# A wait between two halves of the token scatters in a mixture-of-experts routing stage

## Chip, cores and metric

The kernel runs on one core of one Trainium2 chip. The metric is the device time of one execution in microseconds (us); lower is better. Engines are named as in the profile: PE (TensorE, with PEld for its weight loads), DVE (VectorE), ACT (ScalarE), POOL (GpSimd) and SP (SyncE, which here only issues DMAs). A name ending in q is the engine's instruction queue.

## The reference, cut to what matters

Eight batches of 256 image rows and 512 text rows, 256 wide, go through one layer: a state-space tokenizer that makes the image rows, attention, and a mixture of eight experts with two chosen for each token.

```python
h = tok_ref(..., x, 256)                      # image rows, (8, 256, 256)
h = concatenate([h, txt], axis=1)             # (8, 768, 256)
h = h + attn_ref(layernorm(h), Wq, Wk, Wv, Wo)
h = h + ffn_ref(layernorm(h), Wr, br, W1, b1, W2, b2)

# ffn_ref, for the 8 * 768 = 6144 tokens xf
logits = xf @ Wr + br
topk_w, topk_idx = top_k(logits, 2); topk_w = softmax(topk_w)
out = sum over the two chosen experts e of  topk_w * (relu(xf @ W1[e] + b1[e]) @ W2[e] + b2[e])
```

## The kernel before, in words

Four blocks run one after the other, each ended by all engines together: `vandermonde` (the tokenizer), `attention`, `route` and `experts`; a short sum and store of the output follows. All data are float32.

`route` (from L827) is where the change lies. It works on one batch of 768 tokens at a time, as TT = 6 tiles of 128 tokens. Its loop is written once for each engine: batch 0, a hardware loop over pairs of batches (1 and 2, 3 and 4, 5 and 6), batch 7, then a drain. The steps of batch b, with the lines that the prediction speaks of:

- PE, `project`: for each of the six tiles, eight matmuls of the attention output with Wo into one of three PSUM buffers (L955; the trace has two records for each matmul, so 16 for a tile, 96 for a batch). A buffer is free again when DVE has added it, `h1_ready`.
- DVE, `add`: adds the PSUM tile to the residual h1 (L1049) once `oT_free` says that PE is done with that tile, and takes the statistics of the tile before (L1052).
- DVE, `norm`: layer norm of the batch, written to one of two buffers of xn (L1074). It waits for `xn_free`, that is until the scatters which read this buffer two batches earlier have landed.
- PE, `turn`: transposes xn of the *previous* batch (L963). It stands between tiles 2 and 3 of the projections of the current batch, so there is one turn in each round of the loop. ACT copies the result out of PSUM.
- PE, `logits` of the previous batch (L971), behind tile 3; its end is told by `lg_done`.
- DVE, `choose` for the previous batch, behind `add` of tile 3: waits for `lg_done`, adds the bias (L1081), finds the two best experts and the mask of the chosen. The adds of tiles 4 and 5 stand behind it in DVE's order.
- PE, `counts` of the previous batch (L978, L979), behind tile 5, from the mask.
- DVE, `place` for the previous batch, behind `norm` of the current one: the row in the sorted token list for each token and choice, written to idx (L1120), told by `idx_ready`.
- POOL: waits for `idx_ready`, then issues 12 indirect DMAs (six tiles, two choices, L944), each of which scatters 128 rows of 264 numbers to `xs_d` in DRAM. Then it waits until all 12 have landed (16 counts of `scattered` each) and frees the buffer of xn. So the scatters of batch b run beside the projections of batch b + 2.
- SP loads the attention output of batch b + 1 when the projections of batch b - 1 are done, and the experts' weights; ACT loads the residual and stores h1.

In the drain only `turn`, `choose` and `place` of batch 7 are left; then DVE makes the table of tiles for the experts (`tile_table`, L1157 to L1178), SP stores eight blocks of padding rows (L916) behind the table, waits for them (L917) and last for all scatters (L920). The block then ends and `experts` loads the sorted rows.

POOL's loop before:

```python
hold(pool, idx_ready, k * 2 + q + 2)
for t in range(TT):
    for e in range(TOPK):
        pool.indirect_dma_start(out=xs_d, ..., in_=xn[:, q, t, :], ...).then_inc(scattered[q], 16)
pool.wait_ge(scattered[q], k * (TT * TOPK * 16) + TT * TOPK * 16)
pool.nop().then_inc(xn_free, 1)
```

`hold` (L47) is a wait followed by a nop of its own.

Of the kernel before, what the change touches and what calls it, by code (L numbers as in the profile page):

```python
# [23 lines left out]
TT = SEQ // P  # L24
# [3 lines left out]
NE, FF, TOPK = 8, 512, 2  # L28
# [18 lines left out]
def hold(eng, sem, value):  # L47

    eng.wait_ge(sem, value)
    eng.nop(nofuse=True)  # L50
# [776 lines left out]
def route(nc, sem, io, ident, img_d, oT_d, xs_d, acc_d, h1, run, base, exp_i, src_i, tail_i, held_by, wo, wr, br, weights, weights_in):  # L827
# [8 lines left out]
    with ExitStack() as ctx:  # L836
# [36 lines left out]
        norm_dve, pick_dve, place_dve = sem("r_norm_dve"), sem("r_pick_dve"), sem("r_place_dve")  # L873
        scattered = [sem(f"r_scattered{q}") for q in range(2)]
        TURN_AT, LOGITS_AT = 2, 3
        NORM, PICK, PLACE = 2 * TT + 4, 2 * TT + 4, TT + 7

        def loop(iteration, drain, eng):
# [11 lines left out]
        with nc.Block() as block:  # L890
            @block.sync
            def _(sp):
                oT_b = oT_d.rearrange("(b g) p h s -> b p g h s", g=KV)
                sp.dma_start(wo[:], io["Wo"].rearrange("(k p) n -> p k n", p=P)).then_inc(wo_in, 16)
                sp.nop().then_inc(oT_free, 3)

                def load(b, q):
                    for half in range(2):
                        tok = slice(SEQ // 2 * half, SEQ // 2 * (half + 1))
                        for g in range(KV):  # L900
                            sp.dma_start(oT[:, q, g, :, tok], oT_b[b][:, g, :, tok]).then_inc(oT_in[2 * q + half], 16)

                assert NE == NB
                load(0, 0)
                for b in range(NB):
                    if b + 1 < NB:
                        sp.wait_ge(oT_free, b * TT + 3)
                        load(b + 1, (b + 1) % 2)
                    sp.dma_start(b1[:, b], io["b1"][b].rearrange("(c p) -> p c", p=P), allow_slow_non_contiguous=True).then_inc(weights_in, 16)
                    sp.dma_start(w2[:, b], io["W2"][b].rearrange("(c p) f -> p c f", p=P)).then_inc(weights_in, 16)  # L910
                    sp.dma_start(b2[:, b], io["b2"][b].unsqueeze(0).to_broadcast([P, D])).then_inc(weights_in, 16)
                sp.wait_ge(weights_in, 3 * NE * 16)
                sp.wait_ge(table_ready, 1)
                for x in range(NE):
                    row = sp.value_load(tail_i[0:1, x:x + 1], min_val=x * STRIDE, max_val=x * STRIDE + TOK)
                    sp.dma_start(xs_d[bass.ds(row, P), :], pads[:]).then_inc(zeroed, 16)  # L916
                sp.wait_ge(zeroed, 16 * NE)  # L917
                sp.wait_ge(h_stored, 16 * NB)
                for q in range(2):
                    sp.wait_ge(scattered[q], NB // 2 * TT * TOPK * 16)  # L920

            @block.gpsimd
            def _(pool):

                pool.memset(ones[:], 1.0).then_inc(const, 1)
                pool.wait_ge(const, 1)
                pool.affine_select(out=below[:], in_=ones[:], compare_op=ALU.is_gt, fill=0.0, base=0,
                                   pattern=[[1, P]], channel_multiplier=-1).then_inc(const, 1)
                pool.iota(eight[:], [[1, NE]], base=0, channel_multiplier=0, allow_small_or_imprecise_dtypes=True).then_inc(const, 1)
                pool.iota(base[:], [[STRIDE, NE]], base=0, channel_multiplier=0, allow_small_or_imprecise_dtypes=True).then_inc(const, 1)  # L930
                pool.iota(tile_no[:], [[1, NT]], base=0, channel_multiplier=0, allow_small_or_imprecise_dtypes=True).then_inc(const, 1)
                pool.memset(pads[:], 0.0).then_inc(const, 1)
                pool.memset(xn[:, :, :, D + 5:DX], 0.0).then_inc(const, 1)
                pool.iota(tok_i[:], [[SEQ, NB], [P, TT]], base=0, channel_multiplier=1).then_inc(const, 1)
                pool.wait_ge(const, 6)
                pool.memset(pads[:, D + 1:D + 1 + TOPK], -2.0).then_inc(const, 1)
                pool.iota(pads[:, D:D + 1].bitcast(I32), [[0, 1]], base=TOK, channel_multiplier=1).then_inc(const, 1)
                pool.nop().then_inc(xn_free, 2)
                with pool.Fori(0, NB // 2) as k:
                    for q in range(2):  # L940
                        hold(pool, idx_ready, k * 2 + q + 2)
                        for t in range(TT):
                            for e in range(TOPK):
                                pool.indirect_dma_start(out=xs_d, out_offset=bass.IndirectOffsetOnAxis(ap=idx[:, q, e, t:t + 1], axis=0),  # L944
                                                        in_=xn[:, q, t, :], in_offset=None).then_inc(scattered[q], 16)
                        pool.wait_ge(scattered[q], k * (TT * TOPK * 16) + TT * TOPK * 16)
                        pool.nop().then_inc(xn_free, 1)

            @block.tensor
# [418 lines left out]
def program(nc, x, txt, log_dt, inv_A_real, A_imag, B_ri, Wq, Wk, Wv, Wo, Wr, br, W1, b1, W2, b2, rotary, out):  # L1368
# [7 lines left out]
    with ExitStack() as ctx:  # L1376
# [21 lines left out]
        with ExitStack() as held:  # L1398
            def weight(name, shape):
                return held.enter_context(nc.sbuf_tensor(name, shape, F32))  # L1400

            weights = (weight("ew2", [P, NE, FC, D]), weight("eb1", [P, NE, FC]), weight("eb2", [P, NE, D]))
            route(nc, sem, io, ident, img_d, oT_d, xs_d, acc_d, h1, run, base, exp_i, src_i, tail_i, held_by, wo, wr, br, weights, sem("weights_in"))
            experts(nc, sem, io, ident, xs_d, acc_d, acc2_d, exp_i, src_i, held_by, weights)
# [60 lines left out]
```

## Time and profile before

| | us |
|---|---|
| three timed runs | 2412.58, 2404.11, 2404.76 |
| their median | 2404.76 |
| the profiled execution | 2416.94 |
| span of the profiled execution (first to last instruction) | 2414.8 |

The profiled execution is a fourth run; its own time is 12.2 us above the median of the three. The profile gives a span's times from the first instruction. Busy time is what an engine spent in instructions; idle time before an instruction is put down to what ended it. "issue" means that the profile shows nothing that the engine waited for; "remote" that a semaphore released it which the profile can't put down to an instruction or DMA of this core. Matmul ends are modelled. A DMA issued by POOL shows as POOL's own time for issuing it, not as the transfer.

### The profile page before, as it was taken

Reading aid. Unit: us, or ns where it says so; the run is one execution under the profiler, and the core shown is the slowest. Engines: PE = TensorE matmul, PEld = TensorE weight load, DVE = VectorE, ACT = ScalarE, POOL = GpSimd, SP = SyncE. Lnnn points to the kernel's source line nnn. Section 1 sums busy time; section 2 is a strip of 40 time slices with the busy share of each in tenths; the row PEclk is TensorE's granted clock in tenths of the full one; section 3 lists DMA queues with packets and bytes.
Section 4 is the critical chain, followed back from the end, with each engine's and each line's share of the span. In section 5 each row is a group of like instructions: output and inputs, shape, how many; then the busy total and the mean of one; then the engine's idle time right before and its main releaser. Section 6 shows DMA issues by size and latency. Waiting matters only on the chain. (4 is left out here: it accounts for less than half of the span.)

```text
span 2414.8 us, 58770 instructions
## 1 busy us (share of the span) xinstructions
PE 2084.1 (86%) x21124; PEld 1261.9 (52%) x21125; DVE 1778.0 (74%) x3227; ACT 1074.1 (44%) x2468; POOL 900.0 (37%) x857
## 2 busy tenths in 40 slices
PE   0437999999999999999999999976989649999990
PEld 0423444444444444444444444434877549999990
DVE  8518999999999999999999999990434434444442
ACT  2015556555656556565565665550111114444430
POOL 1051444444444344354354353210133334444440
PEclk9987999999999999999999999998988779999995
DMA  4123444444544544544544544525767258888888
GB/s 152 32 72 88 125 120 113 129 116 113 132 114 113 135 111 113 135 110 113 139 110 109 129 116 113 123 67 186 229 209 243 80 167 209 212 211 215 211 179 317
DMA packets 194675, 344.64 MB, mean 143 GB/s; under 512 B 48417, under 2 KB 127777, under 8 KB 194465
## 3 DMA queue, kind: packets, MB, share of 16 engines
q1 hardware_dynamic: 159904, 289.96, 43.4%
q0 software_dynamic: 20736, 32.91, 6.9%
q10 hardware_dynamic: 13824, 18.88, 2.2%
q8 instruction: 143, 2.34, 0.4%
q14 instruction: 68, 0.55, 0.1%
HBM read 229.57 MB, written 105.81 MB: 139 GB/s over the span
## 5 line engine op out<-in xcount | busy, mean ns | idle before, releaser
L694 ACT ACTIVATE a_prob<-ps_s,a_nmax 128x768 f32<-128x768 f32 x768 | 685.9, 897 | 591.1 <-DVE a_nmax L782 591.1
L782 DVE TENSOR_REDUCE a_nmax<-ps_s 128x1 f32<-128x768 f32 x768 | 695.2, 944 | 71.4 <-PE ps_s L626 66.3
L788 DVE STREAM_TRANSPOSE a_probT<-a_prob 128x768 f32<-128x768 f32 x768 | 700.5, 950 | 1.6 <-PE ps_o L633 1.6
L626 PE MATMUL ps_s<-a_kT,a_qT 64*128 64x384 f32 x3072 | 622.7, 520 | 64.6 <-ACT a_prob L694 45.8
L633 PE MATMUL ps_o<-a_probT,a_vrep 32*64 32x384 f32 x12288 | 560.9, 491 | 6.5 <-DVE a_probT L788 4.5
L626 PEld LDWEIGHTS ps_s<-a_kT,a_qT 64*128 64x128 f32 x3072 | 262.7, 188 | 405.9 <-ACT a_prob L694 281.6
L757 POOL TENSOR_TENSOR a_o<-a_o,a_invrow 128x1536 f32<-128x1536 f32 x32 | 110.0, 3437 | 791.3 <-ACT a_o L702 791.3
L633 PEld LDWEIGHTS ps_o<-a_probT,a_vrep 32*64 32x64 f32 x12288 | 243.4, 132 | 293.9 <-issue 130.0
L460 POOL TENSOR_TENSOR a_prod<-a_raw,a_table 128x384 f32<-128x384 f32 x312 | 302.4, 1003 | 22.3 <-ACT a_raw L686 18.8
L1324 POOL DMA_INDIRECT acc_d<-e_y,e_row_i x104 | 161.6, 1554 | 248.7 <-DVE e_y L1344 245.5
L955 PE MATMUL ps_ra<-wo,r_oT 128*128 128x256 f32 x768 | 193.8, 411 | 37.8 <-DMA r_oT<-oT_d 23.8
L1267 PE MATMUL ps_eh<-e_xT,e_w 128*128 128x128 f32 x1664 | 204.1, 276 | 0.0
L1274 PE MATMUL ps_ey<-ew,e_hT 128*128 x832 | 196.6, 379 | 0.0
L1267 PEld LDWEIGHTS ps_eh<-e_xT,e_w 128*128 128x128 f32 x1664 | 195.5, 193 | 0.1
L955 PEld LDWEIGHTS ps_ra<-wo,r_oT 128*128 128x128 f32 x768 | 157.5, 208 | 67.6 <-issue 44.3
L1305 ACT ACTIVATE e_hT<-ps_eh,e_b_now 128x128 f32<-128x128 f32 x416 | 118.6, 368 | 159.1 <-PE ps_eh L1267 121.6
L614 PE MATMUL ps_o<-a_xT,wq 128*128 128x384 f32 x512 | 185.8, 501 | 0.0
L944 POOL DMA_INDIRECT xs_d<-r_xn,r_idx x96 | 92.3, 961 | 201.3 <-DVE r_idx L1120 172.1
L1274 PEld LDWEIGHTS ps_ey<-ew,e_hT 128*128 128x128 f32 x832 | 150.2, 190 | 16.1
L694 ACT ACTIVATION_READ_ACCUMULATOR a_prob<-ps_s,a_nmax 128x1 f32 x768 | 151.1, 197 | 0.0
L614 PEld LDWEIGHTS ps_o<-a_xT,wq 128*128 128x128 f32 x512 | 91.0, 189 | 88.9 <-issue 25.6
L1342 DVE TENSOR_TENSOR e_y<-ps_ey,eb 128x256 f32<-128x256 f32 x104 | 44.2, 425 | 102.5 <-PE ps_ey L1274 101.4
(207 smaller groups left out, 1353.3 us busy)
## 6 DMA issues: line engine op xcount, KB each, us to landing
e_w<-in_L_ffn_W_dram SPq DMA_DIRECT2D x104, 512.0 KB
a_qT<-q_d SPq DMA_DIRECT2D x128, 384.0 KB, 9.0
q_d<-a_qp SPq DMA_DIRECT2D x32, 768.0 KB, 3.8
a_vrep<-v_d SPq DMA_DIRECT2D x128, 192.0 KB, 3.8
a_invrow<-inv_d SPq DMA_DIRECT2D x64, 384.0 KB, 5.3
oT_d<-a_o SPq DMA_DIRECT2D x32, 768.0 KB, 3.3
r_oT<-oT_d SPq DMA_DIRECT2D x64, 384.0 KB, 6.3
e_x<-xs_d SPq DMA_DIRECT2D x104, 132.0 KB
```

The source lines that it names most:

```text
L460: eng.tensor_tensor(scratch[n], a, f, ALU.mult).then_inc(done, 1)
L614: last = pe.matmul(X[:, 0:HALF], w, xn[:, k, HALF * c:HALF * c + HALF], start=(k == 0), stop=(k == KC - 1))
L626: last = pe.matmul(S[:, s % 2, r, 0:HALF], qT[rows, par, 2 * hp + c, P * t:P * t + P], kT[rows, par, :], start=True, stop=True)
L633: last = pe.matmul(O[DH * c:DH * c + DH, q, 0:HALF], vrep[rows, j % NQ, j // NQ, :], keys(par, c, j, rows), start=(j == 0), stop=(j == NJ ...
L694: act.activation(prob[:, s % RING, :].rearrange("p (r k) -> p r k", r=2), S[:, s % 2, :, 0:HALF], ACT.Exp, bias=nmax[:, s % RING:s % RING ...
L782: v.tensor_reduce(nmax[:, s % RING:s % RING + 1], S[:, s % 2, :, 0:HALF], AX.XY, ALU.max, negate=True).then_inc(max_ready, 1)
L788: v.transpose(turned(par, s), prob[:, s % RING, :]).then_inc(t_ready, 1)
L955: last = pe.matmul(A[:, t % 3, 0:D], oT[:, q, c // 2, c % 2, P * t:P * t + P], wo[:, c, :], start=(c == 0), stop=(c == KV * 2 - 1))
L1267: last = pe.matmul(H[:, q, P * f:P * f + P], w1[:, n, c, P * f:P * f + P], xT[:, q, P * c:P * c + P], start=(c == 0), stop=(c == KC - 1))
L1274: last = pe.matmul(Y[:, q, 0:D], hT[:, q, P * c:P * c + P], w2[:, bass.ds(ex, 1), c, :], start=(c == 0), stop=(c == FC - 1))
L1305: last = act.activation(hT[:, q, P * f:P * f + P], H[:, q, P * f:P * f + P], ACT.Relu, bias=b1_now[:, n, f:f + 1], scale=1.0)
L1324: pool.indirect_dma_start(out=(acc_d, acc2_d)[q], out_offset=bass.IndirectOffsetOnAxis(ap=row_i[:, n:n + 1], axis=0), in_=y[:, n, :], in_o ...
```

## The change

POOL waits for the scatters of the first three tiles (six DMAs) to land before it issues those of the last three, and for these in turn. The wait that stood behind all twelve falls together with the second of the two. The number of scatters, their data and their semaphores stay. Nothing else is touched.

```diff
@@ -873,6 +873,7 @@
         scattered = [sem(f"r_scattered{q}") for q in range(2)]
         TURN_AT, LOGITS_AT = 2, 3
+        BURST = 3
         NORM, PICK, PLACE = 2 * TT + 4, 2 * TT + 4, TT + 7
@@ -943,7 +944,8 @@
                             for e in range(TOPK):
                                 pool.indirect_dma_start(out=xs_d, out_offset=bass.IndirectOffsetOnAxis(ap=idx[:, q, e, t:t + 1], axis=0),
                                                         in_=xn[:, q, t, :], in_offset=None).then_inc(scattered[q], 16)
-                        pool.wait_ge(scattered[q], k * (TT * TOPK * 16) + TT * TOPK * 16)
+                            if t % BURST == BURST - 1:
+                                hold(pool, scattered[q], k * (TT * TOPK * 16) + (t + 1) * (TOPK * 16))
                         pool.nop().then_inc(xn_free, 1)
```

## Rows read from the trace of the kernel before

**Rows 1.** The page's first line: the span and its instructions.

```profile
span 2414.8 us, 58770 instructions
```

**Rows 2.** Windows: busy us (instructions) of each engine, granted clock, DMA; the routing stage.

```profile
core 0: us, PE busy (x) PEld busy (x) DVE busy (x) ACT busy (x) POOL busy (x), PEclk, DMA share, GB/s
1652.00:1958.00 306.00, 230.72 (x1088) 198.67 (x1088) 114.22 (x621) 36.78 (x56) 93.73 (x106) 0.81 0.57 190
```

**Rows 3.** Timeline of PE: start us, length us, instruction; four of the eight turns.

```profile
1700.25 1.47 PE L963 MATMUL ps_rx<-ident,r_xn 128*128 128x128 f32 x12
...
1727.10 1.47 PE L963 MATMUL ps_rx<-ident,r_xn 128*128 128x128 f32 x12
...
1887.27 1.47 PE L963 MATMUL ps_rx<-ident,r_xn 128*128 128x128 f32 x12
...
1911.72 0.69 PE L963 MATMUL ps_rx<-ident,r_xn 128*128 128x128 f32 x2 [5.20 <-DVE r_xn L1074]
```

**Rows 4.** Waits, whole span: who waited for whom, us in total, times, longest us.

```profile
POOL xs_d L944 <- DVE r_idx L1120: 172.1, 7, 71.9
...
DVE r_lg L1081 <- remote: 43.0, 6, 10.2
...
DVE h L1049 <- remote: 32.5, 4, 10.6
```

**Rows 5.** Timeline of POOL: first and last scatters of some bursts; idle time before in brackets.

```profile
1725.96 1.13 POOL L944 DMA_INDIRECT xs_d<-r_xn,r_idx  x1 [71.86 <-DVE r_idx L1120]
...
1755.74 0.96 POOL L944 DMA_INDIRECT xs_d<-r_xn,r_idx  x1 [14.72 <-DVE r_idx L1120]
...
1885.97 0.96 POOL L944 DMA_INDIRECT xs_d<-r_xn,r_idx  x1 [18.34 <-DVE r_idx L1120]
...
1899.88 0.96 POOL L944 DMA_INDIRECT xs_d<-r_xn,r_idx  x1 [0.30 <-issue]
1915.53 0.96 POOL L944 DMA_INDIRECT xs_d<-r_xn,r_idx  x1 [14.69 <-DVE r_idx L1120]
...
1932.80 0.95 POOL L944 DMA_INDIRECT xs_d<-r_xn,r_idx  x1 [2.40 <-DMA xs_d<-r_xn,r_idx]
```

**Rows 6.** Timeline of DVE during the second, sixth and seventh bursts.

```profile
1770.11 0.42 DVE L1049 TENSOR_TENSOR h<-ps_ra,h 128x256 f32 x1 [10.60 <-remote]
...
1903.13 0.21 DVE L1081 TENSOR_TENSOR r_lg<-ps_rl,br 128x48 f32<-128x48 f32 x1 [10.14 <-remote]
...
1920.55 0.21 DVE L1081 TENSOR_TENSOR r_lg<-ps_rl,br 128x48 f32<-128x48 f32 x1 [5.81 <-issue]
...
1932.54 0.17 DVE L1161 TENSOR_SCALAR t_ni<-t_n 128x8 int32<-128x8 f32 x1 [2.02 <-remote]
```

**Rows 7.** Timeline of PE: projections and logits, without a burst and beside three bursts.

```profile
1707.62 8.84 PE L955 MATMUL ps_ra<-wo,r_oT 128*128 128x256 f32 x32
...
1759.74 3.62 PE L955 MATMUL ps_ra<-wo,r_oT 128*128 128x256 f32 x16
...
1892.03 2.74 PE L971 MATMUL ps_rl<-wr,r_xT 128*128 128x8 f32 x24
...
1900.24 1.12 PE L955 MATMUL ps_ra<-wo,r_oT 128*128 128x256 f32 x4 [0.19 <-issue]
1903.07 1.02 PE L955 MATMUL ps_ra<-wo,r_oT 128*128 128x256 f32 x4 [1.71 <-issue]
...
1915.23 5.29 PE L971 MATMUL ps_rl<-wr,r_xT 128*128 128x8 f32 x24 [0.69 <-ACT r_xT L1009]
```

**Rows 8.** Timeline of DVE in the round without a burst.

```profile
1716.60 0.42 DVE L1049 TENSOR_TENSOR h<-ps_ra,h 128x256 f32 x1 [2.69 <-PE ps_ra L955]
...
1719.81 2.03 DVE L1074 TENSOR_SCALAR r_xn<-h,r_mv,r_s 128x256 f32 x6
```

**Rows 9.** Timeline of SP, end of the routing stage: the padding stores.

```profile
1944.13 10.04 SPq L916 DMA_DIRECT2D xs_d<-r_pads  x8
```

**Rows 10.** Waits of SP's own queue in the same stretch.

```profile
SPq L890 <- DMA xs_d<-r_pads: 1.2, 1, 1.2
```

## The prediction

> **What bounds the kernel now.** I read first the span and the split by stage. Of the 2414.8 us [rows 1], routing takes 306, and only there POOL scatters; the reader should see that PE is busy 230.72 of these 306 us, so PE is neither saturated nor idle [rows 2]. The profiled execution took 2416.94 us, 12.2 above the median of 2404.76; I work out a difference from the trace and take it off the median.
>
> Next, the rhythm of the stage, from PE's turns, one to a round. Between the first two no scatter is in flight, and the round takes 1727.10 - 1700.25 = 26.85 us. The next five rounds, from 1727.10 to 1887.27, take 160.17 us or 32.03 each, with the same work for PE [rows 3]. These five rounds are the ones that run beside bursts 1 to 5 of scatters; the last one, to 1911.72, runs beside burst 6. So 5.2 us a round are to be explained.
>
> Then the waits. DVE idles 43.0 us in six places ahead of the logits' bias and 32.5 us in four ahead of an add, and both times the releaser is "remote": a semaphore came late and no instruction accounts for it [rows 4]. Last, the timelines side by side. Burst 6 starts at 1885.97 and its last issue ends at 1899.88 + 0.96 = 1900.84 [rows 5]. PE ends the logits at 1892.03 + 2.74 = 1894.77 [rows 7], which is all that DVE's bias add needs. It starts at 1903.13 [rows 6]: 8.4 us late, and 2.3 us after the burst's last issue. POOL itself, where it has nothing else to wait for, finds its scatters landed 2.40 us after the last issue (burst 8, at 1932.80) [rows 5]. DVE's table, stuck with "remote" beside burst 7, is let go at 1932.54, within 0.26 us of that [rows 6]. PE stutters in the same stretch, with gaps inside a run of matmuls in which it waits for no semaphore (0.19 and 1.71 us in burst 6) [rows 7]. So what releases DVE is that the scatters have landed, and the stall stands on the path: the adds of tiles 4 and 5, the norm, and the next turn queue behind that bias add.
>
> When does the stall begin? In burst 7 the logits end at 1915.23 + 5.29 = 1920.52 and DVE reads them at 1920.55, 5.0 us into the burst: no delay [rows 5 to 7]. In burst 2, started at 1755.74, tile 3 is projected by 1759.74 + 3.62 = 1763.36, 7.6 us in, and DVE's add comes at 1770.11, 6.7 us late [rows 5 to 7]. The onset lies between 5 and 7.6 us, about the time of four to six issues. Why semaphores are late then, the trace doesn't show; I argue from its timing.
>
> **The change, part by part.**
>
> *Removed and added instructions.* In each of eight batches one wait at the end becomes a hold with a nop, and one hold is added in the middle. The instructions themselves take well under 0.1 us of POOL, an estimate from the 0.30 us between two issues, which holds more than that [rows 5]. The 12 scatters stay.
>
> *The added wait on POOL.* Eleven steps take 1899.88 - 1885.97 = 13.91 us, 1.265 each, so six issues take 5 x 1.265 + 0.96 = 7.3 us, and the landing 2.4 more: 9.7 us for a half, 19.4 for a batch, where before it was 13.91 + 0.96 + 2.4 = 17.3. Behind the added wait stand POOL's other six scatters, and behind these `xn_free`. POOL has room: it idles at least 14.69 us ahead of bursts 2 to 7 [rows 5], so even with a round shorter by 5.2 the 2.1 us cost nothing. If that cover went, they would cost 2.1 a round. The buffer of xn is the next to be late: free 19.4 us after a burst's start, wanted about 20.8 after it (17.6 + 3.2, below).
>
> *The stalls in the five rounds.* Count from the start of a burst. The first half lands at 9.7. The logits end at 1894.77 - 1885.97 = 8.8; late semaphores then come at 9.7 and not at 17.2 (1903.13 - 1885.97). PE ends tile 5 at 8.8 + 8.84 = 17.6, by the run of tiles 4 and 5 in the burst-free round [rows 7]. From the add of tile 5 to the norm's write are 1719.81 - 1716.60 = 3.2 us [rows 8] and on to the next burst 1725.96 - 1719.81 = 6.15 [rows 5]. If tile 5 is told at once, the next burst starts at 17.6 + 9.4 = 27.0, and a round takes what PE needs, 26.85. If it is told only when the second half lands, 19.4 + 9.4 = 28.8. Tile 5 ends 7.9 us into the second half, beyond the onset, but a round that ends late gives PE a head start over the next burst. I take the middle, 27.8: 5 x (32.03 - 27.8) = **21 us less**. Ends: 5 x (32.03 - 28.8) = 16.1 and 5 x (32.03 - 26.85) = 25.9.
>
> *The last round.* From DVE's late read to the last turn are 1911.72 - 1903.13 = 8.6 us now. With the change tile 5 is added at 1894.77 + 8.84 = 1903.6, or with the landing of the second half at 1885.97 + 19.4 = 1905.4; 3.2 for the norm and 2.0 for its six writes [rows 8] bring the turn to 1908.8 or 1910.6. I take **2 us less**, ends 1.1 and 2.9.
>
> *The drain.* Bursts 7 and 8 follow each other without idle time but the landing, so four halves take 38.8 us from 1915.53: to 1954.3. Beside it runs SP: pads issued until 1944.13 + 10.04 = 1954.17 [rows 9], then 1.2 us of waiting for them [rows 10], 1955.4. The four landings are covered by 1.1 us, and without that cover they would cost about 2.1 for each of two batches. DVE's 2.02 us ahead of the table could go too [rows 6], and then POOL ends last and only 1.1 is won. If each landing took 1 us longer, it would cost 4 - 1.1 = 2.9. I take 0, ends 1.1 less and 2.9 more.
>
> The sum: 21 + 2 + 0 = 23 us less. Against the profiled execution that is 2416.94 - 23 = 2394; against the median, 2404.76 - 23 = **2382**. The ends are 16.1 + 1.1 - 2.9 = 14 and 25.9 + 2.9 + 1.1 = 30, so 2375 to 2391. A measurement of this kernel tells about 0.5%, 12 us, from no change.
>
> **The rivals.**
>
> *The waits are hidden and so is everything else: no change.* The late semaphores could come from something that the number of scatters in flight doesn't set, or could be larger in the profiled execution than in the timed ones, which are 12.2 us shorter. Then the mid-waits fall into POOL's idle time, the drain costs 0 to 2.9, and the time is 2405, from 2400 to 2410. For it: the trace names no cause. Against: 12.2 us is less than half of the 5 x 5.2 = 26 us that the rounds lose, so the timed runs must have most of the loss; the releases follow the landings; and the round without a burst has no such stall. The Trainium skill, page "SBUF — State Buffer", section "Who interferes with whom", speaks for this rival: a DMA never contends with a compute engine, and PE and ACT never wait on anyone. By that rule PE's gaps in the burst aren't the scatters' doing, and splitting them gives 2405. The trace bears the rule out poorly here, since the 1.71 us gap inside a run of matmuls lies in the burst [rows 7]. Chance 0.22.
>
> *The second half takes the place of the first: slower.* POOL issues the seventh scatter about 0.3 us after the landing. If DVE's late semaphore isn't through by then, it stays stuck to the landing of the second half, 19.4 instead of 17.2 after the start. That is 2.2 us in each of six rounds and 2.2 in the drain, some 15 us more: 2420. The point that decides: whether a delayed semaphore is seen in the gap between landing and next issue. For it: POOL and DVE are let go 0.26 us apart [rows 5, 6], so the gap is narrow. Against: even if DVE starts only after the seventh issue, the first 5 us of a burst don't hold semaphores back (burst 7). Chance 0.11.
>
> *The split doesn't drain.* The count at the middle, 96 of 192, is reached only when all six have landed, as no other scatter is out then; so the change does what it says.
>
> **How the numbers follow.** Forecast 0.67, no change 0.22, slower 0.11. All of the forecast's range (2375 to 2391; with a spread of the runs 2373 to 2393) is faster by more than 12 us. For 8 in 10 the range must take in the no-change case, so 2373 to 2410. Faster 0.67, same 0.22, slower 0.11.
>
> **What the changed profile would show.** Right: POOL's 12 issues split in two groups with a gap near 2.4 us; turns near 27.8 us apart; L1081's "remote" waits short, ended about 10 us after a burst's start; PE's gaps inside the runs gone; the routing stage near 283 us. Wrong: L1081 still released 2.3 us after the twelfth issue (slower rival); L1081 early but the turns still 32 us apart; a stall with the first issue of the second half; POOL landing well after SP's pads at the end; or a norm that waits for xn.

## The result and the profile after

The changed kernel takes 2396.22 us (median of 10 runs, 2393.22 to 2399.99). Runs of the kernel before on the same chip, with the three shown above, have a median of 2409.58 (10 runs, 2404.11 to 2417.06). The ratio is 0.9946, 95% interval [0.9933, 0.9959]: 13.4 us less. The interval doesn't reach 1, and the size just passes the 12 us (0.5%) that the prediction took a measurement to tell. Forecast were 23 us less and 2382 us, from 2375 to 2391. The sign held. The time lies 5 us above that range; only the wider one, up to 2410, which takes in the no-change case, holds it. The size forecast was 1.7 times the measured one.

The profiled execution took 2396.76 us. Its span, and PE's turns, which answer to [rows 1, 3]:

```profile
span 2394.6 us, 58782 instructions
```

```profile
1724.19 1.47 PE L965 MATMUL ps_rx<-ident,r_xn 128*128 128x128 f32 x12
...
1758.76 2.74 PE L973 MATMUL ps_rl<-wr,r_xT 128*128 128x8 f32 x24
1761.36 7.15 PE L957 MATMUL ps_ra<-wo,r_oT 128*128 128x256 f32 x32
...
1811.99 3.62 PE L957 MATMUL ps_ra<-wo,r_oT 128*128 128x256 f32 x16
...
1864.26 1.47 PE L965 MATMUL ps_rx<-ident,r_xn 128*128 128x128 f32 x12
...
1887.33 2.82 PE L965 MATMUL ps_rx<-ident,r_xn 128*128 128x128 f32 x12 [5.36 <-DVE r_xn L1076]
```

Five rounds take 1864.26 - 1724.19 = 140.07 us, 28.0 each, where [rows 3] gave 32.03: 20.1 us less, 21 forecast. The last round is 23.07 us against 24.45: 1.4 less, 2 forecast. The run of tiles 4 and 5 beside burst 2 stands as one piece of 32 records in 7.15 us; the gaps of [rows 7] are gone.

The timeline of POOL (split bursts 2 and 4, last issues) and that of DVE beside them, which answer to [rows 5, 6]:

```profile
1761.18 0.96 POOL L945 DMA_INDIRECT xs_d<-r_xn,r_idx  x1 [0.30 <-issue]
1764.37 0.96 POOL L945 DMA_INDIRECT xs_d<-r_xn,r_idx  x1 [2.24 <-DMA xs_d<-r_xn,r_idx]
...
1815.81 0.96 POOL L945 DMA_INDIRECT xs_d<-r_xn,r_idx  x1 [0.30 <-issue]
1822.03 0.95 POOL L945 DMA_INDIRECT xs_d<-r_xn,r_idx  x1 [5.26 <-DMA xs_d<-r_xn,r_idx]
...
1828.35 0.96 POOL L945 DMA_INDIRECT xs_d<-r_xn,r_idx  x1 [0.30 <-issue]
...
1926.22 0.96 POOL L945 DMA_INDIRECT xs_d<-r_xn,r_idx  x1 [0.30 <-issue]
```

```profile
1748.87 2.03 DVE L1076 TENSOR_SCALAR r_xn<-h,r_mv,r_s 128x256 f32 x6 [6.46 <-POOLq L50]
...
1763.51 0.21 DVE L1083 TENSOR_TENSOR r_lg<-ps_rl,br 128x48 f32<-128x48 f32 x1 [3.69 <-remote]
...
1818.28 0.42 DVE L1051 TENSOR_TENSOR h<-ps_ra,h 128x256 f32 x1 [6.53 <-remote]
...
1834.40 2.03 DVE L1076 TENSOR_SCALAR r_xn<-h,r_mv,r_s 128x256 f32 x6 [4.20 <-POOLq L50]
```

Two things are to be seen. First, what lets DVE go isn't the landing. In burst 4 the sixth issue ends at 1815.81 + 0.96 = 1816.77, DVE's late add starts at 1818.28, 1.5 us later, and POOL sees the six landed only at 1822.03. In burst 2 it is 1.4 us after the issue (1763.51 against 1762.14), and the landing is seen at 1764.37. Second, a new wait: DVE stands ready to write xn and waits for its buffer, which POOL frees when the second half has landed, 5.1 us after its last issue in burst 4 (1829.31 to 1834.40) and 2.9 to 5.8 us in bursts 1, 2 and 5. The waits in total, answering to [rows 4]:

```profile
POOL xs_d L945 <- DMA xs_d<-r_xn,r_idx: 27.4, 9, 5.7
...
DVE r_xn L1076 <- POOLq L50: 20.4, 5, 6.5
...
DVE r_lg L1083 <- remote: 12.0, 3, 4.2
```

The end of the stage, SP's timeline (padding stores, first load of the experts) and the waits of SP's queue, which answer to [rows 9, 10]:

```profile
1914.47 8.89 SPq L917 DMA_DIRECT2D xs_d<-r_pads  x8
1937.77 0.37 SPq L1232 DMA_DIRECT2D e_x<-xs_d  x1
```

```profile
SPq L891 <- PEq L891: 8.1, 1, 8.1
SPq L921 <- DMA xs_d<-r_xn,r_idx: 5.2, 1, 5.2
```

The padding is out at 1923.36, yet the experts load at 1937.77. SP waits for the last scatters, then 8.1 us more at the block's end, and the last issue of POOL ends at 1926.22 + 0.96 = 1927.18, 10.6 us ahead of that load. From the last turn to the load are 1937.77 - 1887.33 = 50.4 us. In the kernel before these two rows, POOL's last issue and the first load, are

```profile
1946.73 0.96 POOL L944 DMA_INDIRECT xs_d<-r_xn,r_idx  x1 [0.30 <-issue]
```

```profile
1958.33 0.37 SPq L1230 DMA_DIRECT2D e_x<-xs_d  x1
```

10.6 us apart as well, and 46.6 us after the last turn. That the padding was not the end before either, a row of SP's waits there shows: behind the 1.2 us for its padding [rows 10], SP's queue waits 1.8 us more at the block's end.

```profile
SPq L890 <- PEq L890: 1.8, 1, 1.8
```

So the drain is 3.8 us longer: 20.1 + 1.4 - 3.8 = 17.7 us less by the trace. Of the 20.2 us between the two profiled executions some 3 lie ahead of the stage, where nothing was changed.

### The profile page after: what moved, and what is told of

Same layout as the page of the kernel before. It is cut to its first block and busy times, and to the rows that moved or that the text cites. A ratio compares the mean times of both kernels' runs of the same rounds, so it can differ in the third digit from the quotient of the medians.

```text
span 2394.6 us, 58782 instructions
## 1 busy us (share of the span) xinstructions
PE 2065.1 (86%) x21124; PEld 1253.4 (52%) x21125; DVE 1778.2 (74%) x3227; ACT 1073.5 (45%) x2468; POOL 900.3 (38%) x857
## 5 line engine op out<-in xcount | busy, mean ns | idle before, releaser
L957 PE MATMUL ps_ra<-wo,r_oT 128*128 128x256 f32 x768 | 180.7, 397 | 30.8 <-DMA r_oT<-oT_d 23.6
L957 PEld LDWEIGHTS ps_ra<-wo,r_oT 128*128 128x128 f32 x768 | 151.4, 199 | 54.1 <-issue 25.3
```

The lines of the kernel that those rows point to most:

```text
L957: last = pe.matmul(A[:, t % 3, 0:D], oT[:, q, c // 2, c % 2, P * t:P * t + P], wo[:, c, :], start=(c == 0), stop=(c == KV * 2 - 1))
```

## The experiments

Rounds are the mean of the five between the second and seventh turns; drain is from the last turn to the experts' first load; the last column is from the end of POOL's last issue to that load. Each ratio is to runs of the kernel before on the same chip as the run; these chips differ, so ratios compare better than times. All computed from each run's timeline as above.

| run | median us | ratio to before | round | drain | issue to load |
|---|---|---|---|---|---|
| before (first profile) | 2409.58 | 1 | 32.03 | 46.6 | 10.6 |
| split (the change) | 2396.22 | 0.9946 [0.9933, 0.9959] | 28.01 | 50.4 | 10.6 |
| c1, c3, c4: before again | 2415.3, 2410.28, 2409.48 (one run each) | | 32.11, 30.92, 30.97 | 46.8, 46.6, 46.6 | 10.8, 10.6, 10.6 |
| c2: split again | 2396.1 | 0.997 [0.9959, 0.9982] | 27.99 | 50.5 | 10.6 |
| e1: pause, no wait | 2390.62 | 0.9907 [0.9891, 0.9922] | 26.69 | 51.0 | 10.6 |
| e2: groups of four | 2414.52 | 1.0013 [1.0004, 1.0023] | 30.08 | 54.5 | 10.6 |
| e4: last two unsplit | 2392.91 | 0.992 [0.9906, 0.9935] | 28.12 | 46.4 | 10.5 |
| e6: met wait only | 2411.53 | 1.0002 [0.9991, 1.0012] | 30.93 | 46.8 | 10.9 |
| e7: short pause | 2395.03 | 0.9925 [0.9908, 0.9941] | 28.36 | 48.5 | 10.6 |
| e8: pause in first six | 2383.06 | 0.9876 [0.986, 0.9893] | 26.17 | 46.5 | 10.6 |
| e9: double pause | 2412.38 | 1.0037 [1.0023, 1.0052] | 29.57 | 55.6 | 10.6 |
| e10: pause after four | 2391.7 | 0.9908 [0.9887, 0.9929] | 26.12 | 50.7 | 10.6 |

**c1_before_again.** The kernel before, not edited.

> The unchanged kernel, profiled once more. The three timed runs known at first were 2404 to 2413 us and the first profiled one 2416.94. Theory A (the late semaphores cost about the same in every run): five rounds between the second and seventh turns again near 32.0 us each, routing stage near 306 us. Theory B (their cost varies from run to run, and the first profile caught a slow one): rounds between 29.5 and 31.5 us and a time near 2405 to 2410.

Rounds of 32.11 us at 2415.3 us: what theory A expected. Two later profiles say otherwise, below.

**e1_pause_no_wait.** POOL clears a scratch tile in place of the wait for the landing (the edit is shown against the split):

```diff
-                            if t % BURST == BURST - 1:
-                                hold(pool, scattered[q], k * (TT * TOPK * 16) + (t + 1) * (TOPK * 16))
+                            if t == 2:
+                                hold(pool, paused, k * 2 + q + 1)
+                                pool.memset(pause_t[:], 0.0).then_inc(paused, 1)      # 128 x 2560
+                        pool.wait_ge(scattered[q], k * (TT * TOPK * 16) + TT * TOPK * 16)
```

> POOL clears a scratch tile of 128x2560 between the sixth and seventh scatter (about 2.3 us, by 1.37 us for 128x1536), in place of waiting for the landing; the wait behind all twelve stays. Theory landing (what matters is that the six have landed): unloaded bursts are like the split, since 2.3 us is about their landing; where the first half lands in 5 us or more, the logits are read late. Theory pause (a break in POOL's issues is enough): rounds of 27 to 28.5 us everywhere, xn free some 3 us earlier than in the split in loaded bursts, 2393 to 2398 us. Theory instruction (only a real wait on the scatters helps): rounds as before, some 32 us, L1081 late, 2408 to 2414 us.

The pause theory holds and did better than it expected: rounds of 26.69 us, in which PE is busy for 132.97 of 133.45 us, and 2390.62 us. POOL's timeline in burst 2, and DVE's and PE's beside it:

```profile
1759.20 0.96 POOL L946 DMA_INDIRECT xs_d<-r_xn,r_idx  x1 [0.30 <-issue]
1760.16 2.25 POOL L950 MEMSET r_pause<- 128x2560 f32 x1
1762.57 0.97 POOL L946 DMA_INDIRECT xs_d<-r_xn,r_idx  x1 [0.16 <-issue]
```

```profile
1761.61 0.21 DVE L1086 TENSOR_TENSOR r_lg<-ps_rl,br 128x48 f32<-128x48 f32 x1 [3.58 <-remote]
```

```profile
1726.69 1.47 PE L968 MATMUL ps_rx<-ident,r_xn 128*128 128x128 f32 x12
...
1756.76 2.83 PE L976 MATMUL ps_rl<-wr,r_xT 128*128 128x8 f32 x24
...
1860.14 1.47 PE L968 MATMUL ps_rx<-ident,r_xn 128*128 128x128 f32 x12
```

The logits end at 1759.59; DVE reads them at 1761.61, 1.45 us after the sixth issue's end at 1760.16, while POOL clears. Nothing waits for a landing there, and the break works as well. The landing theory falls, for what lets DVE go.

**e2_burst_2.** Two mid-waits (against the split):

```diff
-        BURST = 3
+        BURST = 2
```

> Three groups of four scatters with two mid-waits in place of one. Theory xn (after the split, the landing of the last group and the buffer of xn bound the rounds): one more landing of 2.2 to 5.7 us in each burst makes xn later by as much; rounds of 30 to 31 us against 28.0, drain 4.5 us longer than with the split: 2410 to 2418 us. Theory semaphores (late semaphores still cost most of what is left): rounds of 27 us or less, 2390 to 2395 us.

Rounds of 30.08 us, a drain 4.0 us longer than the split's, 2414.52 us: the xn theory. DVE waits 35.1 us for xn, against 20.4 with one mid-wait:

```profile
DVE r_xn L1076 <- POOLq L50: 35.1, 6, 9.3
```

**e4_last_two_unsplit.** The loop's body becomes a function, `scatter`. The loop runs over the first six batches; the last two are written out behind it, without the mid-wait (against the split):

```diff
+                        if (split and t % BURST == BURST - 1) or t == TT - 1:
+                            hold(pool, scattered[q], k * (TT * TOPK * 16) + (t + 1) * (TOPK * 16))
...
-                with pool.Fori(0, NB // 2) as k:
+                with pool.Fori(0, NB // 2 - 1) as k:
+                    for q in range(2):
+                        scatter(k, q, True)
+                for q in range(2):
+                    scatter(NB // 2 - 1, q, False)
```

> The split for batches 0 to 5, twelve in a row for batches 6 and 7, which are written out behind the loop. Theory drain (the two added waits of the last two batches are paid in full, as POOL's last landing ends the stage): drain 4.2 us shorter than with the split, 46 us from the last turn to the experts' first load, time 2391 to 2393 us. Theory padding (SP's padding stores end the stage): no difference from the split, 2396 us. If the 8 us between the last landing and the first load come from POOL leaving its hardware loop, writing the last two batches out takes them away too: 2383 to 2386 us.

The drain falls from 50.4 to 46.4 us and the time to 2392.91 us: what the split adds to the last two batches is paid. Not all of the 4.0 us shows in this profile: its last round is 24.52 us against 23.07, so from the seventh turn to the load only 2.6 us are won. The distance from POOL's last issue to the load stays at 10.5 us although POOL leaves no loop there, so that part isn't the loop's exit.

**e6_met_wait_only.** A wait in the middle that has long been met (against the kernel before):

```diff
+                            if t == 2:
+                                hold(pool, idx_ready, k * 2 + q + 2)
```

> Between the sixth and seventh scatter POOL only repeats the wait on idx that it has long met, with its nop: a wait in the code, next to no break in the issues. Theory break (a stretch of some 1.4 us without a new scatter lets the late semaphores through): rounds as before, 31.5 to 32.5 us, time 2406 to 2413 us. Theory instruction (a wait and a nop of POOL are enough to let them through): rounds of 27 to 28 us, 2388 to 2395 us.

2411.53 us, ratio 1.0002: no effect, so a wait instruction as such does nothing. The rounds of 30.93 us lie below what either theory named, as do those of c3 and c4. Its waits are close to those of the kernel before (43.0 us there for this row):

```profile
DVE r_lg L1083 <- remote: 49.1, 6, 10.2
```

**e7_pause_short.** As e1, with a tile of 128x1024, 0.97 us (against e1):

```diff
-        pause_t, paused = sb("r_pause", [P, 2560]), sem("r_paused")
+        pause_t, paused = sb("r_pause", [P, 1024]), sem("r_paused")
```

> The cleared tile is 128x1024 in place of 128x2560, so the break between the sixth and seventh scatter is about 1.1 us in place of 2.4. In the runs so far DVE was let go 1.31 to 1.5 us after the sixth issue's end. Theory break: 1.1 us is just too short, the logits are read only behind the twelfth scatter in most bursts, rounds of 30 to 32 us, 2402 to 2411 us. If what counts is only that the queue of issues gets shorter by any amount: in between, rounds near 28.5 us, 2394 to 2400 us.

My theory that 1.1 us is too short a break fell: 2395.03 us and rounds of 28.36 us, as the alternative had it. The semaphores are late all the same, 35.2 us over six reads of the logits. In four of the six bursts the read now comes before the twelfth issue, in bursts 3 and 4 behind it:

```profile
DVE r_lg L1086 <- remote: 35.2, 6, 6.4
```

**e8_pause_first_six.** The pause of e1 for batches 0 to 5, none for the last two, in a loop split as in e4:

```diff
+                        if rest and t == 2:
+                            hold(pool, paused, k * 2 + q + 1)
+                            pool.memset(pause_t[:], 0.0).then_inc(paused, 1)
```

> The pause of 2.25 us for batches 0 to 5 and none for batches 6 and 7, written out behind the loop; no wait for a landing in the middle. Theory drain (each added microsecond in the last two batches is paid, and POOL's last issue ends the stage 10.5 us later): rounds of 26.7 us as with the pause everywhere, drain 46.4 us against 51.0, time 2385 to 2387 us. If the padding stores bound the end by then: 2388 to 2391 us.

2383.06 us, 1.2% below the kernel before, and the best of all. Rounds are (1855.67 - 1724.82) / 5 = 26.17 us and the drain is 1924.20 - 1877.70 = 46.5. The padding is out at 1920.82, so it doesn't bind:

```profile
1724.82 1.47 PE L973 MATMUL ps_rx<-ident,r_xn 128*128 128x128 f32 x12
...
1855.67 1.47 PE L973 MATMUL ps_rx<-ident,r_xn 128*128 128x128 f32 x12
...
1877.70 2.82 PE L973 MATMUL ps_rx<-ident,r_xn 128*128 128x128 f32 x12 [5.44 <-DVE r_xn L1084]
```

```profile
1908.67 12.15 SPq L917 DMA_DIRECT2D xs_d<-r_pads  x8
1924.20 0.37 SPq L1240 DMA_DIRECT2D e_x<-xs_d  x1
```

The rounds are shorter than the 26.85 us of [rows 3]. PE is busy throughout, and what differs is its granted clock, given as a share of full speed: two of the five rounds run at 1.00, all of it at 2.4 GHz, and three at 0.94, a mean over stretches at 2.4 and at 1.2 GHz. Two of them (columns as in [rows 2]):

```profile
1724.82:1749.98 25.16, 25.16 (x138) 22.63 (x136) 12.01 (x69) 4.56 (x7) 12.88 (x13) 1.00 0.78 257
1749.98:1776.82 26.84, 26.84 (x137) 23.78 (x136) 13.71 (x75) 4.56 (x7) 13.92 (x14) 0.94 0.83 283
```

**e10_pause_after_four.** The pause of e1 two scatters earlier (against e1):

```diff
-                            if t == 2:
+                            if t == 1:
```

> The same pause, but behind the fourth scatter, from 4.8 to 7.2 us after the burst's start, before the logits end (8.8 us). Theory backlog (what delays semaphores builds up over five or six scatters in a row): the logits are read on time, since the second run of scatters is young, and tile 5 is told up to 3 us late behind the twelfth; rounds of 27 to 28.5 us, 2391 to 2399 us. Theory window (semaphores get through only in a break): the logits wait for the end of the twelfth issue, rounds of 32 to 34 us, 2408 to 2420 us.

The backlog theory. The pause of burst 2 is over at 1761.65, and DVE reads the logits on PE's own word; the add of tile 5, deep in the second run of scatters, is late:

```profile
1761.32 0.21 DVE L1086 TENSOR_TENSOR r_lg<-ps_rl,br 128x48 f32<-128x48 f32 x1 [1.71 <-PE ps_rl L976]
...
1771.25 0.42 DVE L1054 TENSOR_TENSOR h<-ps_ra,h 128x256 f32 x1 [5.50 <-remote]
```

Rounds are 26.12 us, better than expected. That a late tile 5 costs little because PE has three PSUM buffers of head start is argued, not shown. The last round takes 25.21 us against 21.54 in e1, so the whole is no faster than e1.

**c2_split_again.** The split, not edited.

> The changed kernel as it is, once more, on another chip than its first timing. Theory: rounds between the second and seventh turns near 28.0 us again, part of the first halves landing in 5 us or more, DVE waiting some 20 us in all for the buffer of xn, the last issue 10.5 to 10.9 us ahead of the experts' first load; 12 to 16 us below the kernel before. If the first profile was a lucky one: rounds of 29 us and more.

Rounds of 27.99 us, 18.3 us of waiting for xn, 2396.1 us: the split repeats to a tenth of a microsecond in rounds, drain and time. The kernel before took 2403.6 us on this chip (16 runs, 2396.27 to 2407.46), so the gain there is 7.5 us, less than the 12 to 16 expected: between the two chips the split stays and the kernel before moves by 6 us.

**e9_pause_double.** Two clearings in a row (against e1):

```diff
                             if t == 2:
-                                hold(pool, paused, k * 2 + q + 1)
-                                pool.memset(pause_t[:], 0.0).then_inc(paused, 1)
+                                hold(pool, paused, k * 4 + q * 2 + 1)
+                                pool.memset(pause_t[:], 0.0).then_inc(paused, 1)
+                                hold(pool, paused, k * 4 + q * 2 + 2)
+                                pool.memset(pause_t[:], 0.0).then_inc(paused, 1)
```

> Two clearings of 2.25 us behind the sixth scatter, so a break of about 4.8 us and no wait for a landing: it copies a first half that lands late. Theory xn (behind a late second half DVE waits for the buffer of xn, and so the round grows although no semaphore is late): logits read on time, DVE waiting 4 to 6 us for xn in most rounds, rounds of 28 to 30 us against 26.7 with one clearing; drain 5 us longer than with one clearing; 2400 to 2408 us. If xn has room for it: rounds of 26.7, only the drain longer, 2395 us.

Rounds of 29.57 us and 38.3 us of waiting for xn: the xn theory. The time, 2412.38 us, is above its range, so this pause costs more than it gives back.

```profile
DVE r_xn L1081 <- POOLq L954: 38.3, 6, 8.1
```

**c3_before_third, c4_before_fourth.** The kernel before, not edited.

> The unchanged kernel once more, since its timed runs spread over 2396 to 2417 us and those of the split over 2393 to 2400. Theory rounds (what varies is how much the late semaphores cost): a profiled time near 2403 to 2408 goes with rounds of 29.5 to 31 us, one near 2415 with 32. Theory elsewhere (what varies lies outside the routing stage): rounds of 31.8 to 32.2 us whatever the time.

> As for the run before it, a further profile of the unchanged kernel: rounds near 32 us if the cost of the late semaphores doesn't vary, 29.5 to 31 us in a run near 2405 us if it does.

Rounds of 30.92 us at 2410.28 and of 30.97 at 2409.48. With the two earlier profiles (32.03 at 2416.94, 32.11 at 2415.3), five rounds differ by some 5.5 us and the times by 5 to 7. So what varies lies in the rounds, as theory rounds had it, though the two times lie above the 2403 to 2408 that it named. The two turns of c3 that bound its five rounds:

```profile
1725.11 1.47 PE L963 MATMUL ps_rx<-ident,r_xn 128*128 128x128 f32 x12
...
1879.71 1.47 PE L963 MATMUL ps_rx<-ident,r_xn 128*128 128x128 f32 x12
```

The late semaphores don't differ in total: DVE's waits for "remote" ahead of logits and adds are 75.5 and 74.7 us in the two slower profiles, 76.0 and 76.0 in c3 and c4. PE's granted clock does: 0.87 and 0.88 over the five rounds against 0.91 and 0.92, and with it PE's busy time. The five rounds of the first profile, of c3 and of the split:

```profile
1727.10:1887.27 160.17, 146.28 (x682) 124.30 (x681) 65.13 (x360) 22.89 (x35) 57.57 (x61) 0.87 0.63 210
1725.11:1879.71 154.60, 141.88 (x682) 121.20 (x681) 65.01 (x360) 22.79 (x35) 57.54 (x61) 0.91 0.65 217
1724.19:1864.26 140.07, 132.08 (x682) 116.69 (x680) 62.87 (x349) 22.81 (x35) 56.61 (x59) 0.96 0.72 240
```

Of the 5.6 us between the first two rows, 4.4 are PE's busy time. Of the 20.1 us between the first and the last, 14.2 are. So part of what the split gains in the rounds comes with a higher granted clock. No run holds the clock fixed, so how much is the clock's and how much the semaphores' stays open, and so does whether the stalls bring the clock down.

## Why the prediction missed, point by point

Of the 9.6 us between the 23 forecast and the 13.4 measured, the trace has 3.8 in the drain, 0.9 in the five rounds and 0.6 in the last one. The other 4.3 are the difference between 17.7 us by the two traces and 13.4 by the medians. Two of the signs that the prediction named for being wrong came: POOL landing well after SP's pads, and a norm that waits for xn.

*The bound and the late semaphores: right.* The rounds beside bursts were held up, in part at least, by semaphores that came late during a run of scatters, and a break after six takes most of that away. e6 shows that it is the break and not the instruction.

*What lets them through: wrong.* "What releases DVE is that the scatters have landed" took a coincidence for the cause: unloaded, the landing is seen 2.2 to 2.4 us after the last issue and DVE goes on 2.1 to 2.4 us after it. Where the landing takes 5.26 us the two part, and e1 waits for no landing in the middle. A break in the issues is enough. The trace of the kernel before already spoke against the landing. In burst 2 the late add starts at 1770.11 [rows 6], while the last issue, at 1769.63, ends only at 1770.59. In burst 3 the late add comes through at 1799.22, between the eighth and the ninth issue, 3.9 us after PE ended tile 3 (1791.73 + 3.62 = 1795.35):

```profile
1791.73 3.62 PE L955 MATMUL ps_ra<-wo,r_oT 128*128 128x256 f32 x16
1799.22 0.42 DVE L1049 TENSOR_TENSOR h<-ps_ra,h 128x256 f32 x1 [7.74 <-remote]
1799.26 0.96 POOL L944 DMA_INDIRECT xs_d<-r_xn,r_idx  x1 [0.30 <-issue]
```

So a late semaphore can come through even within a run of twelve; a break shortens the delay. e10 adds that it needn't stand where the late semaphore is; what seems to count is how many scatters were issued in a row before.

*"The landing 2.4 more": mis-sized, and xn with it.* That price came from the one landing that the trace showed, ahead of burst 8, where little else moves. The first halves of bursts 1 and 4 took 5.7 and 5.3 us to land, those of the other six 2.2 to 2.9. Bursts 1 and 4 are the ones into which ACT's load of the residual falls. It starts 2.8 us into burst 1 (from 1723.06) and 3.0 us into burst 4 (from 1809.49), but 2.2 us ahead of burst 2 (from 1754.86). Three rows of ACT's queue:

```profile
1725.87 0.39 ACTq L1022 DMA_DIRECT2D h<-img_d  x1
...
1752.69 0.40 ACTq L1022 DMA_DIRECT2D h<-img_d  x1
...
1812.49 0.39 ACTq L1022 DMA_DIRECT2D h<-img_d  x1
```

In c2 the slow halves are those of bursts 1 and 3 (5.8 and 4.5 us), and there the load starts 2.8 and 3.0 us into these two; in its burst 4, with the load 0.7 us in, the half took 2.8. So the slow landing goes with the load's place; that the load causes it is argued, since no run moves the load alone. The Trainium skill, page "DMA: Bandwidth & Descriptors", section "Anatomy of one DMA — SWDGE (gpsimd) path", puts the fixed cost of a DMA issued by POOL at some 2.0 us, most of it the receipt for the last byte. The rows of 2.2 to 2.4 us agree; those of 5 do not, and here the measurement decides. The buffer of xn was to be free 19.4 us after a burst's start and wanted at 20.8. In bursts 1, 2, 4 and 5 it was free at 20.4 to 25.8 and wanted at 16.5 to 20.7. It was wanted earlier because DVE read the logits ahead of the landing, and because PE's run of tiles 4 and 5 took 7.15 us in bursts 1, 2 and 5, at a granted clock of 1.00, in place of the 8.84 of the burst-free round at 0.94. In all DVE waited 20.4 us. e1 gives back the landing and gains 5 x (28.01 - 26.69) = 6.6 us in the rounds, while e2, with two landings, and e9, with twice the pause, lose. So the forecast of 27.8 us a round met the measured 28.0 for a wrong reason: the late tile 5, on which it rested, was replaced by the wait for xn. That was luck. Nor is 26.85 us what PE needs: it is the round at 0.94, and at 1.00 it takes 25.16 (e8). The prediction's sums left the granted clock out.

*"The four landings are covered by 1.1 us": wrong, 3.8 us.* I took SP's padding for the end of the stage. In the kernel before, the padding's end and POOL's lay close together, and I didn't look at what follows POOL's last landing, nor at SP's second wait of 1.8 us at the block's end. In all fourteen profiles the experts' first load starts 10.5 to 10.9 us after POOL's last issue, whether the padding ends 3 us before that load or 21. So POOL ended the stage all along and there was no cover: the 2.1 us for each of two batches that the prediction named for that case, 4.2, are nearly what was measured.

*The size against the median.* The loss in the rounds was read off one execution with 32.03 us a round; two of the four profiles of the kernel before show 30.9. With these, 5 x (30.95 - 28.0) = 14.7, and 14.7 + 1.4 - 3.8 = 12.3 us, close to the 13.4 measured. On the chip of c2 the gain was 7.5, so the size hangs on how fast the kernel before runs.

*The rivals.* That everything else is hidden fell, since the rounds did shorten. The Trainium skill's rule beside it, page "SBUF — State Buffer", section "Who interferes with whom", that PE and ACT never wait on anyone and no DMA contends with a compute engine, isn't borne out in its effect: PE's gaps come with twelve issues in a row and go with a break of some 2 us (gaps of up to 0.5 us are left in e7). Whether SBUF has a part in it no run here shows. That the second half merely takes the place of the first fell as well: the logits are read before the seventh issue.

*Still open.* What in the chip delays the semaphores during a run of scatter issues, whether it is semaphores alone (PE's gaps inside a run of matmuls wait for none), what sets PE's granted clock in the rounds, and what the 8 us between POOL's last landing and the next block consist of.

## What to carry to other kernels

Where engines wait with no visible releaser during a long run of scatters issued by POOL, break the run up, after four to six here, with a pause of some 2 us of POOL work; don't wait for the landing, whose length depends on the other traffic and which frees buffers later. Leave out the break where POOL itself ends the stage. And before a cost is called covered, check in the trace what the end of the stage follows, and read the size of a stall from more than one execution, with PE's granted clock beside it.

## What the runs showed of the hardware that was not expected

During a run of twelve scatter issues by POOL, 1.26 us apart, semaphores between PE and DVE come up to 8.7 us late, and PE's matmuls have gaps of up to 1.7 us. With a break of 2.4 us after the sixth issue (e1) they come through 1.4 to 1.5 us after that issue's end, whether or not the scatters have landed. A break of 1.1 us gives back part, and one after the fourth issue shortens the five rounds as much as one after the sixth. After POOL's last issue the next block's first load comes 10.5 to 10.9 us later in all fourteen profiles. In seven of them, those in which the padding is out 10 us or more before that load, SP's queue waits 8.1 us at the block's end.
